# The first phase and attention of a vision block as one program, the first image ahead of the second

## The chip, the cores and the metric

One Trainium2 chip, eight cores, one program on each. Sixteen images are split into two per core, and the cores don't talk to each other. The metric is the device time in microseconds of the slowest core; "the time" of a kernel is the median of several executions.

## The reference

For each image of 56 x 56 pixels and 64 channels, in float32:

```
x  = x + dwconv3x3(x)                        # per channel, with bias
n  = layernorm(x);  q, k, v = n@Wq, n@Wk*s, n@Wv          (8 heads of 8)
lepe = dwconv5x5(v)
row attention:    softmax over the 56 pixels of a row    (+ mask_w), times v
column attention: softmax over the 56 pixels of a column (+ mask_h), times the row result
x  = x + (attention + lepe) @ Wo
x  = x + gelu(layernorm(x) @ W1) @ W2
```

## The kernel before

Everything is written out by hand: each engine has its own program, a list of instructions in a fixed order, and engines wait on semaphores. Four blocks follow each other, and between them all engines meet at barriers and the semaphores are cleared (`Alloc.close`).

**First phase**, `conv_phase("pos")`: band matrices are built on TensorE (PE), ScalarE (ACT) and VectorE (DVE) from the taps. PE makes the position convolution in 16 groups of four channels; DVE adds them to `total`. Then comes the layernorm over four **units**, an image's half each (u = 0, 1 the first image, 2, 3 the second): mean and shift (DVE), square (ACT), variance (DVE), root (ACT), reciprocal `flip` (DVE), `inverse` with a correction step (GpSimd, POOL), `scale` (DVE), `high` (ACT, bf16 part), `low` (DVE or POOL, the rest), two blocks of seven transposes on PE, and two copies out (ACT and DVE) into `xn`, which holds a normalised image with channels on partitions. Beside it, masks and weights are prepared, POOL clears the tiles of the first unit's keys and queries, and SyncE (SP) copies mask rows within SBUF (L310) and stores x1 in 16 DMAs (L1469).

**Attention**, `attention_phase`: 16 chunks of 14 lines, seven pairs of lines each (one for each half of the partitions), eight chunks by rows and eight by columns. A chunk pair is a unit of keys and queries, of which two sets of tiles exist (w = 0, 1). `project` (PE, L951), high and low parts (ACT L1121, DVE L1226), then DMAs spread them over eight heads (`fill_k` L754 and `fill_q` L761, six and four heads by SP, two and four by POOL). For each pair of lines: `scores` (L996), `line_max` (DVE L1245), after seven of them the transpose of the maxima, `negate` (ACT L1127), `fill_max` by DMA (L782); then the transposed scores `scores_t` (L1025, L1030), the exponential (ACT L1139), the products with the values (L1045) and their transposes. `first()` is a prologue that fills the pipeline for the first chunks; `body` is the loop. Before the first product, `first()` clears the key tile of unit 1 (ACT L1167), the query tile of unit 1 (POOL L904), sets ones, and builds the values (`build_vx`, L1153). ACT's order in it decides when the first negated maxima leave.

**Then** the 5 x 5 convolution of v, `conv_phase("lepe")`, and the MLP, `mlp_phase`. Every order of steps is written out by hand, as here for DVE in the first phase:

```
for step, u in ((center, 0), (center, 1), (finished, 0), (variance, 0), (center, 2), ...
                (turn_copy, 0), (flip, 3), (scale, 2), (scale, 3), (low_rest, 2), (turn_copy, 1),
                (low_rest, 3), (turn_copy, 2), (turn_copy, 3)):
    step(u)
```

Of the kernel before, what the change touches and what calls it, by code (L numbers as in the profile page):

```python
# [40 lines left out]
class Alloc:  # L41

    def __init__(self, nc, ctx, tag):
        self.nc, self.ctx, self.tag, self.sems = nc, ctx, tag, []
        ctx.callback(self.close)
# [61 lines left out]
class Taps:  # L107
# [3 lines left out]
    def __init__(self, al, R, taps_d, bias_d):  # L111
        self.R, self.D, self.taps_d, self.bias_d = R, 2 * R + 1, taps_d, bias_d
        self.name = n = f"r{R}_"
        self.tap3 = al.sb(n + "tap3", [96, C], BF16)
        self.pick = al.sb(n + "pick", [96, 6 * C // WB, WB], BF16)
        self.bsel = al.sb(n + "bsel", [96, RB, WB], BF16)

    def work_in(self, al):

        sb, sem, n = al.sb, al.sem, self.name  # L120
        work = sb(n + "work", [96, 6 * C], F32)
# [67 lines left out]
@dataclass(frozen=True)  # L189
class Image:  # L190
# [13 lines left out]
class AttentionSetup:  # L204

    def __init__(self, nc, ctx, shared, mask_d, w_d, b_d, ln_g, ln_b):
        self.shared = shared
        self.mask_d, self.w_d, self.b_d, self.ln_g, self.ln_b = mask_d, w_d, b_d, ln_g, ln_b
        al = Alloc(nc, ctx, "set")
# [18 lines left out]
        self.kx_clear, self.early_done = sem("kx_clear"), sem("early_done")  # L228
# [58 lines left out]
    def clear_banks(self, act, blank, banks):  # L287

        for ps in banks:
            act.activation(ps, blank[:, 0:1].to_broadcast([128, 512]), ACT.Copy).then_inc(self.banks_zero, 1)  # L290

# [68 lines left out]
    def weights(self, dve, banks, stage):  # L360
# [24 lines left out]
        elif stage == 2:  # L385
# [6 lines left out]
            done(carry(dve, self.ident_b[:, :], ident[:, :]))  # L392
# [179 lines left out]
def attention_phase(nc, tag, setup, xn, v_d, row_d, att_d, o_sb, o_out):  # L572
# [3 lines left out]
    with ExitStack() as ctx:  # L576
        al = Alloc(nc, ctx, tag)
        sb, sem = al.sb, al.sem
        k_hi2 = [sb(f"k_hi2{w}", [128, UW], BF16) for w in range(2)]
        k_lo2 = [sb(f"k_lo2{w}", [128, UW], BF16) for w in range(2)]  # L580
        q_unit = [setup.q_unit0[:, :], setup.shared.q_unit1]
        qk_hi = [sb(f"qk_hi{w}", [128, UW], BF16) for w in range(2)]
        qk_lo = [sb(f"qk_lo{w}", [128, UW], BF16) for w in range(2)]
        q_hilo = [sb(f"q_hilo{w}", [128, UW], BF16) for w in range(2)]
        kx, mvt = setup.shared.kx, setup.shared.mvt
        qx = [setup.shared.qx0, sb("qx1", [128, NH, UW], BF16)[:, :, :]]
        KX_ROW = [setup.shared.band_row, setup.shared.input_row]
        QX_ROW = [setup.shared.band_row, KXW]
        mneg = [sb(f"mneg{u}", [64, 2, L], BF16) for u in range(2)]
        vf = [sb(f"vf{u}", [128, PAIRS * C], F32) for u in range(2)]  # L590
        vx = setup.vx
        mm = [sb(f"mm{u}", [128, PAIRS * NH], BF16) for u in range(2)]
        prob = [sb(f"prob{t}", [128, NH, L], F32) for t in range(3)] + [setup.mask_f[0]]
        pvt = sb("pvt", [128, PVT, 2, 64], F32)
        rec = [sb(f"rec{u}", [128, PAIRS * NH], F32) for u in range(2)]
        ident, ident_b, both, mask_f, mt, bias, bv = setup.ident, setup.ident_b, setup.both, setup.mask_f, setup.mt, setup.bias, setup.bv
        w1, w2, w1v, w2v = setup.w1, setup.w2, setup.w1v, setup.w2v

        s_ps = [al.ps(f"s_ps{u}", [128, 512], F32) for u in range(2)]
        st_ps = [al.ps(f"st_ps{u}", [128, 512], F32) for u in range(2)]  # L600
        pvt_ps = al.ps("pvt_ps", [128, 2, 256], F32)
        pv_ps = al.ps("pv_ps", [128, 8 * 128], F32)
        pj = [al.ps("pj", [128, 512], F32)[:, :], pv_ps[:, 512:1024]]
        turned = s_ps[1][:, :].bitcast(BF16)[0:PAIRS * NH, 0:128]

        cleared = sem("cleared")
        x_clear, q_clear = sem("x_clear"), sem("q_clear")
        x_mask = sem("x_mask")
        kmask_in = setup.kmask_in
        pvt_clear = sem("pvt_clear")  # L610
        mvt_set = [sem(f"mvt_set{u}") for u in range(2)]
        ones_one, ones_set = sem("ones_one"), sem("ones_set")
        eyes = sem("eyes")
        kx_in = [sem(f"kx_in{w}") for w in range(2)]
        kx_in_sw = [sem(f"kx_in_sw{w}") for w in range(2)]
        qx_in = [sem(f"qx_in{w}") for w in range(2)]
        qx_in_sw = [sem(f"qx_in_sw{w}") for w in range(2)]
        qu_in = [sem(f"qu_in{w}") for w in range(2)]
        hq_in = [sem(f"hq_in{w}") for w in range(2)]
        k2_in = [sem(f"k2_in{w}") for w in range(2)]  # L620
        mx_first = sem("mx_first")
        mx_in = [sem(f"mx_in{u}") for u in range(2)]
        v_io = [sem(f"v_io{u}") for u in range(2)]
        qk_proj, v_proj = sem("qk_proj"), sem("v_proj")
        s_done, mt_done = sem("s_done"), sem("mt_done")
        st_done, pv_done = sem("st_done"), sem("pv_done")
        pvt_out, sel_done = sem("pvt_out"), sem("sel_done")
        qk_high, qk_low, exp_done = sem("qk_high"), sem("qk_low"), sem("exp_done")
        v_sb = sem("v_sb")
        max_done, neg_done = sem("max_done"), sem("neg_done")  # L630
        rec_done, norm_done = sem("rec_done"), sem("norm_done")
        vx_done = sem("vx_done")

        def lines(t):

            return (t if isinstance(t, bass.AP) else t[:, :]).rearrange("p (l q) -> p l q", q=L)

        def by_line(i, t):

            if i.rows:  # L640
                return t[:, 0:HALF].rearrange("p (l q) -> p l q", q=L)
            return t[:, 0:HALF].rearrange("p (q l) -> p l q", q=L)

        def chunk_tokens(dram, i, v, rows):

            if rows:
                return dram.rearrange("b (g l) q c -> (b g) q l c", l=LINES)[4 * i.at + v]
            return dram.rearrange("b q (g l) c -> b g q l c", l=LINES)[i.at, v]


        def loop(eng, body, first):

            first()
            for rows in (True, False):
                for at in range(B):
                    for v in range(4):
                        body(Image(at, rows), v)


        def cnt(i, v, per, plus):  # L660

            return i.n * (4 * per) + (v * per + plus)

        def chunk(i, v, d):

            q, v2 = divmod(v + d, 4)
            at = i.at + q
            if isinstance(at, int) and i.rows and at >= B:
                return Image(at - B, False), v2
            if isinstance(at, int) and not i.rows and at < 0:  # L670
                return Image(at + B, True), v2
            return Image(at, i.rows), v2

        def is_there(i, v):

            return i.rows or not i.known or i.at < B

        def is_first(i, v):

            return i.rows and i.known and i.at == 0 and v == 0  # L680

        def wait(eng, s, val):

            if val > 0:
                eng.wait_ge(s, val)


        def pair(i, v, j):

            return 28 * i.n + 7 * v + j  # L690

        def place(n):

            k, t = divmod(n, 4 * PAIRS)
            return Image(k % B, k < B), t // PAIRS, t % PAIRS

        def groups(pairs):

            return (pairs + 1) // 2

        def dma_count(i, v, per):

            return i.n * 2 * per + (v // 2 + 1) * per


        def unit_count(i, per, plus=0):

            return i.n * per + (per + plus)


        def projected(i, v, j):

            c, th = PROJECT_AT.get(j, (None, None))
            if v % 2 or c is None or not is_there(*chunk(i, v, 4 + c)):
                return None
            return (*chunk(i, v, 4 + c), th)

        def valued(i, v, j):

            c = VALUES_AT.get(j)  # L720
            if v % 2 == 0 or c is None:
                return None
# [1454 lines left out]
```

## Time and profile before

| | |
|---|---|
| median of three runs | 384.16 us (382.39 to 385.91) |
| profiled execution | 385.25 us, span of its slowest core 383.4 us |
| spans of the eight cores | 377.7 to 383.4 us |
| granted clock of TensorE, mean by core | 0.841 to 0.864 |
| busy in the span: PE, DVE, ACT, POOL | 290.5, 244.8, 245.9, 167.4 us |
| first phase | start to about 72 us |
| attention | about 74 to 279 us |
| second convolution and MLP | 282 us to the end |

Times in the profile count from the first instruction of the slowest core, core 1. A share of the span says little here, because the stages have different limits: the prologue of attention waits where its loop computes. A row of a timeline reads: start, duration, engine, line, operation, out<-in, shapes, count of merged instructions, and in brackets the idle time ahead of it with what ended it.

### The profile page before, as it was taken

The numbers are of one execution on the slowest core, as the hardware profiler recorded it, in microseconds if no ns is written. First come the engines' busy times: TensorE is split into PE (matmuls) and PEld (weight loads), VectorE is DVE, ScalarE is ACT, GpSimd is POOL, SyncE is SP. The second block draws the span as 40 slices with busy tenths as digits, with TensorE's granted clock in tenths as the row PEclk, the third lists the DMA queues.
The fourth block names the chain that finished last, engine by engine and source line by source line (L and its number), as shares of the span: only waits on it lengthen the run. The fifth ranks groups of instructions, "written<-read, shape, count | busy, mean of one in ns | idle before, by whom it ended". The sixth has DMA issues, their size and how long they took to land. (4 is left out here: it accounts for less than half of the span.)

```text
span 383.4 us, 13012 instructions; the slowest of 8 cores (377.7 to 383.4 us)
## 1 busy us (share of the span) xinstructions
PE 290.5 (76%) x5318; PEld 191.2 (50%) x5318; DVE 244.8 (64%) x457; ACT 245.9 (64%) x466; POOL 167.4 (44%) x229
## 2 busy tenths in 40 slices
PE   2986402555799998799659899999759794777984
PEld 2775402321456564455325445555447694545763
DVE  4959988576566667657626565562159497678721
ACT  5992944579286677877517657666459824366872
POOL 8599888253041323203104132311054892159970
PEclk9999855655689999999969999999955597659999
DMA  3961087326576747478857376732138709001112
GB/s 85 191 143 19 13 158 148 73 64 157 124 164 134 160 99 153 97 146 174 157 118 176 79 170 145 161 67 46 23 77 176 146 10 165 3 1 24 44 44 65
DMA packets 83965, 40.27 MB, mean 105 GB/s; under 512 B 74114, under 2 KB 77826, under 8 KB 83906
## 3 DMA queue, kind: packets, MB, share of 16 engines
q1 hardware_dynamic: 80734, 37.13, 47.3%
q0 software_dynamic: 2496, 2.20, 2.3%
q8 instruction: 42, 0.69, 0.8%
q10 hardware_dynamic: 676, 0.11, 0.2%
q14 instruction: 17, 0.14, 0.1%
HBM read 9.08 MB, written 8.03 MB: 45 GB/s over the span
## 5 line engine op out<-in xcount | busy, mean ns | idle before, releaser
L1245 DVE TENSOR_REDUCE att_mm<-att_s_ps 128x8 bf16<-128x448 f32 x112 | 69.2, 622 | 51.4 <-PE att_s_ps L996 48.5
L1139 ACT ACTIVATE att_prob<-att_st_ps 128x448 f32<-128x448 f32 x84 | 45.1, 543 | 31.4 <-PE att_st_ps L1030 30.4
L782 POOL DMA_DIRECT2D band_lo<-att_mneg x16 | 8.3, 524 | 86.0 <-ACT att_mneg L1127 78.4
L1045 PEld LDWEIGHTS att_pvt_ps<-att_prob,set_vx 128*18 128x18 f32 x1344 | 18.9, 99 | 27.9 <-ACT set_mask_f L1139 10.4
L1045 PE MATMUL att_pvt_ps<-att_prob,set_vx 128*18 128x56 f32 x1344 | 28.1, 218 | 5.9 <-ACT set_mask_f L1139 3.3
L1121 ACT ACTIVATE att_qk_hi<-att_pj,set_bias 128x392 bf16<-128x392 f32 x28 | 16.4, 587 | 18.8 <-PE att_pj L951 18.6
L1226 DVE SCALAR_TENSOR_TENSOR att_qk_lo<-att_pj,set_bias,att_qk_hi 128x392 bf16<-128x392 f32 x28 | 17.4, 622 | 17.3 <-ACT att_qk_hi L1121 17.3
L1153 ACT ACTIVATE set_vx<-att_vf 56x224 f32<-56x224 f32 x64 | 25.9, 404 | 2.0 <-DMA att_vf<-row_attention 0.8
L996 PE MATMUL att_s_ps<-band_hi,set_q_unit 120*56 120x448 bf16 x112 | 23.5, 420 | 3.7 <-ACT att_mneg L1127 1.9
L951 PE MATMUL att_pj<-xn,set_w 128*64 128x392 bf16 x112 | 18.0, 403 | 10.7 <-DVE att_qk_lo L1226 5.3
L1025 PE MATMUL att_st_ps<-band_hi,set_both 122*56 122x448 bf16 x112 | 21.4, 375 | 5.5 <-DMA band_hi<-att_mneg 5.5
L1604 PE MATMUL pos_tr_ps<-pos_ident_b,pos_hl 128*128 128x128 bf16 x56 | 6.5, 310 | 21.9 <-POOL pos_hl L1405 21.7
L996 PE MATMUL att_s_ps<-inputs 120*56 120x448 bf16 x112 | 21.4, 370 | 2.1 <-issue 2.1
L1161 ACT ACTIVATE att_pvt<-att_pvt_ps 128x224 f32<-128x224 f32 x56 | 19.9, 355 | 4.4 <-PE att_pvt_ps L1045 3.8
L1501 POOL TENSOR_TENSOR inputs<-inputs 128x480 bf16<-128x480 f32 x16 | 22.5, 1436 | 0.3
L1030 PE MATMUL att_st_ps<-band_lo,att_k_hi 128*56 128x448 bf16 x112 | 21.3, 372 | 0.0
L1030 PE MATMUL att_st_ps<-band_lo,att_k_lo 128*56 128x448 bf16 x112 | 21.2, 369 | 0.0
L1621 ACT ACTIVATE band_hi<-lepe_cv_ps 128x448 bf16<-128x448 f32 x32 | 16.9, 577 | 6.3 <-PE lepe_cv_ps L1564 6.3
L1025 PE MATMUL att_st_ps<-band_lo,set_both 122*56 122x448 bf16 x112 | 20.6, 358 | 0.0
L1564 PE MATMUL lepe_cv_ps<-keep_r_tap,keep_r_pick 96*128 96x64 bf16 x224 | 16.5, 241 | 5.0 <-PEq L50 4.7
L2018 ACT ACTIVATE mlp_ht<-mlp_h_ps,mlp_b 128x392 f32<-128x392 f32 x32 | 17.2, 582 | 4.8 <-PE mlp_h_ps L1949 4.4
L1030 PE MATMUL att_st_ps<-att_qx,att_k_hi 128*56 128x448 bf16 x112 | 20.2, 353 | 0.0
(238 smaller groups left out, 849.4 us busy)
## 6 DMA issues: line engine op xcount, KB each, us to landing
att_k_hi<-att_qk_hi SPq DMA_DIRECT2D x16, 196.0 KB, 3.5
att_k_lo<-att_qk_lo SPq DMA_DIRECT2D x16, 196.0 KB, 4.1
inputs<-band_hi SPq DMA_DIRECT2D x4, 686.0 KB
pos_total<-inputs SPq DMA_DIRECT2D x4, 448.0 KB, 5.9
inputs<-in_x SPq DMA_DIRECT2D x16, 105.0 KB, 3.6
inputs<-v_scratch SPq DMA_DIRECT2D x16, 105.0 KB, 3.4
x_scratch<-pos_total SPq DMA_DIRECT2D x16, 98.0 KB
att_q_hilo<-att_qk_hi SPq DMA_DIRECT2D x8, 196.0 KB, 3.0
```

The source lines that it names most:

```text
L951: ins = pe.matmul(bank(i, th)[cs, 0:HALF].rearrange("p (a b) -> p a b", b=PAIRS), w[:, cs], x, start=part == 0, stop=part == 1)
L996: ins = pe.matmul(s_ps[j % 2][64 * r:64 * r + L, 0:S8].rearrange("p (s k) -> p s k", k=L), q_unit[w][0:120, L * ln:L * ln + L], k[0:120, : ...
L1025: pe.matmul(out[rs], both[0:122, rs], mvt[u][0:122, j, :, :].rearrange("p s q -> p (s q)"), start=True, stop=False)
L1030: ins = pe.matmul(out[64 * r:64 * r + L].rearrange("p (s q) -> p s q", q=L), k[:, L * ln:L * ln + L], q[:, :, ln, :], start=False, stop=n ...
L1045: ins = pe.matmul(pvt_ps[32 * a:32 * a + 18, n % 2, 64 * h:64 * h + L], vx[v][:, at:at + 18], prob[n % 4][:, 4 * h + a, :], start=True, st ...
L1139: act.activation(out, src, ACT.Exp).then_inc(exp_done, 1)
L1153: act.activation(dst[rows_, :, :, h, r, 0:8], src[rows_, :, :, h, :], ACT.Copy).then_inc(vx_done, 1)
L1161: act.activation(pvt[:, n % PVT:n % PVT + 2, :, 0:L], pvt_ps[:, :, 0:128].rearrange("p n (h q) -> p n h q", q=64)[:, :, :, 0:L], ACT.Copy) ...
L1226: dve.scalar_tensor_tensor(qk_lo[w][:, cols].rearrange("p (l q) -> p l q", q=L), by_line(i, bank(i, th)), bias[:, 0:1], qk_hi[w][:, cols]. ...
L1245: dve.tensor_reduce(mm[v % 2][:, NH * j:NH * j + NH], s_ps[j % 2][:, 0:S8].rearrange("p (s k) -> p s k", k=L), AX.X, ALU.max).then_inc(max ...
L1501: pool.tensor_tensor(x_lo[:, cs].rearrange("p c n j -> p c (n j)"), x[:, :, :, :, cs].rearrange("p n s j c -> p c (n s j)"), x_hi[:, cs].r ...
L2018: act.activation(ht[v][:, f, HALF * h:HALF * h + HALF], h_ps[f][:, 0:HALF], ACT.Gelu, bias=b1[:, f:f + 1]).then_inc(gelu_done, 1)
```

## The change

Both phases are built as functions per engine and `run` chains them in one block: each engine goes from the first phase into attention as soon as its own list allows, and only semaphores order them. All allocations of both phases share one owner and are closed together after attention; that also holds for MLP's. The layernorm of the **first image** (units 0 and 1) stays in the first phase; the steps of the second image's units 2 and 3 move into the prologue `first()` of attention: shift, mean, variance and flip on DVE, square, root, high and copies on ACT, inverse, **scale** (was DVE's) and low part on POOL, the transposes (`turn`) on PE behind the early scores. `total`, `xc`, `hl`, `sq`, `st` and the taps no longer have tiles of their own but lie in attention's: `total` in the tiles of the second unit, `xc` and most of `hl` in its query tile `qx1`, one `hl` in `pvt`, `st` in `prob`; PSUM is shared likewise. That brings waits: projections wait for the copies of the first image (`rows_ready`), ACT and SP wait for x1 to be stored before they write unit 1's tiles (`stored`), POOL's memsets of `pvt` and `qx1` and ACT's clear of `pvt_ps` wait for the second image's turned tiles (`turned`). Clears of `kx[1]` and unit rows move ahead into the first phase on ACT; POOL's clears of the first unit's queries go behind `inverse(1)`; the mask copies for unit 1's keys (2 of L310) go behind the first unit's keys in SP's queue; the ones move from DVE to POOL; the copy of the identity is made once. The core of the diff:

```
+            setup.spread_masks(sp, ((1, 0), (1, 1)))          # SP, first(): behind keys_twice(0)
             store_v(i, 0)
             store_v(i, 1)
             sp.wait_ge(x_clear, 2)
+            front.rest.stored(sp)
             keys_and_units(i, 1)
...
-            pool.memset(qx[1] ..., 0.0).then_inc(q_clear, 1)
             fill_k(pool, i, 0, K_POOL, kx_in_sw)
+            ones(0)
+            ones(1)
+            pool.wait_ge(ones_one, 8)
+            pool.sem_inc(ones_set, 1)
+            front.rest.inverse(pool, 2)
+            front.rest.scale(pool, 2)
+            front.rest.inverse(pool, 3)
             fill_q(pool, i, 0, Q_POOL, qx_in_sw)
+            front.rest.low_part(pool, 2)
+            front.rest.scale(pool, 3)
+            front.rest.low_part(pool, 3)
+            front.rest.turned(pool)
+            pool.memset(pvt ..., 1.0).then_inc(pvt_clear, 1)
             pool.wait_ge(x_clear, 2)
             fill_k(pool, i, 1, K_POOL, kx_in_sw)
+            pool.memset(qx[1] ..., 0.0).then_inc(q_clear, 1)
+            pool.wait_ge(q_clear, 1)
...
+            front.rest.rows_ready(pe, 0)                       # PE, first()
             project 0, 1; project_v 0, 1
+            front.rest.rows_ready(pe, 1)
             project 2, 3; early scores of chunks 0 and 1, maxima(0)
+            front.rest.turn(pe, 1)
             pe.wait_ge(eyes, 1)
+            pe.wait_ge(st_clear, 2)
...
             high 0, 1                                          # ACT, first()
+            front.rest.rows_ready(act, 0)
+            clear(st_ps[0][:, :])
+            clear(st_ps[1][:, :])
+            front.rest.square(act, 2)
+            front.rest.square(act, 3)
+            front.rest.stored(act)
             high(i, 2, 0), high(i, 2, 1)
+            front.rest.root(act, 2)
             high(i, 3, 0), high(i, 3, 1)
+            front.rest.root(act, 3)
             act.activation(mneg..., ACT.Exp)
+            front.rest.high(act, 2)
+            front.rest.high(act, 3)
             negate(i, 0)
             act.wait_ge(mvt_set[0], PAIRS)
             fill_max(act, i, 0, mx_first)
             build_vx, chunks 0 and 1
+            front.rest.turn_copy(act, 2)
+            front.rest.turn_copy(act, 3)
+            front.rest.turned(act)
+            clear(pvt_ps[:, :, :]...)
             act.wait_ge(pvt_clear, 1)
...
             low 0, 1, memsets                                  # DVE, first()
+            front.rest.shift(dve, 2)
+            front.rest.mean(dve, 3)
+            front.rest.shift(dve, 3)
             values(i, 0), values(i, 1)
+            front.rest.variance(dve, 2)
+            front.rest.variance(dve, 3)
             low(i, 2), flip(2), low(i, 3), flip(3)
             line_max ..., in it mask_rows_t(dve, 1, 0) behind the first of chunk 1
+            for u in range(2, 4):
+                front.rest.turn_copy_second(dve, u)
```

Last steps of the first phase after the change, per engine: DVE mean and shift of 0 and 1, variances, flips, mean(2), scales, lows, copies; ACT unit rows of `q_unit1`, squares, roots, `masks_back`, the second `clear_keys`, highs, copies; POOL inverse(0), inverse(1), four `clear_heads`.

## Rows read from the trace of the kernel before

**Rows 1.** A window in mid-attention: busy (x instructions) by engine, PEclk, DMA, GB/s

```profile
120.00:240.00 120.00, 104.23 (x1972) 58.70 (x1968) 73.23 (x123) 81.05 (x184) 25.73 (x50) 0.97 0.67 141
```

**Rows 2.** Timeline of PE, 59 to 105 us

```profile
59.62 1.65 PE L1604 MATMUL pos_tr_ps<-pos_ident_b,pos_hl 128*128 128x128 bf16 x14 [16.98 <-POOL pos_hl L1405]
...
74.71 0.86 PE L951 MATMUL att_pj<-xn,set_w 128*64 128x392 bf16 x4 [3.62 <-DVE att_pv_ps L1265]
...
95.77 0.58 PE L996 MATMUL att_s_ps<-band_hi,set_q_unit 120*56 120x448 bf16 x2 [1.88 <-ACT att_mneg L1127]
...
99.62 0.59 PE L1025 MATMUL att_st_ps<-band_hi,set_both 122*56 122x448 bf16 x2
...
104.22 0.38 PE L996 MATMUL att_s_ps<-inputs 120*56 120x448 bf16 x2 [1.93 <-issue]
```

**Rows 3.** Timeline of DVE, end of the first convolution

```profile
34.68 0.64 DVE L99 TENSOR_TENSOR set_ident_b<-set_ident 128x128 bf16<-128x128 f32 x1
...
44.08 1.08 DVE L1748 TENSOR_REDUCE pos_st<-pos_total 128x14 f32<-128x896 f32 x1
```

**Rows 4.** Timeline of POOL, and of DVE beside it at 58 us

```profile
52.78 0.21 POOL L1526 TENSOR_SCALAR pos_st<-pos_st 128x14 f32<-128x14 f32 x1
...
54.01 0.21 POOL L1535 TENSOR_TENSOR pos_st<-pos_st 128x14 f32<-128x14 f32 x1
...
57.60 1.88 POOL L1405 TENSOR_TENSOR pos_hl<-pos_xc,pos_hl 128x896 bf16<-128x896 f32 x1
...
58.49 1.94 DVE L1766 TENSOR_TENSOR pos_xc<-pos_xc,pos_st 128x896 f32<-128x896 f32 x1
...
59.56 0.93 POOL L1526 TENSOR_SCALAR pos_st<-pos_st 128x14 f32<-128x14 f32 x1
...
74.39 5.33 POOL L904 MEMSET att_qx<- 128x6272 f32 x1 [7.13 <-POOLq L50]
...
106.07 1.12 POOL L782 DMA_DIRECT2D band_lo<-att_mneg  x2 [13.93 <-ACT att_mneg L1127]
...
367.95 3.33 POOL L1897 TENSOR_TENSOR mlp_x<-mlp_x,mlp_b 120x448 f32<-120x448 f32 x3
```

**Rows 5.** Timeline of ACT, 45 to 98 us, with one row of DVE

```profile
45.81 1.28 ACT L1656 ACT_TABLE_LOAD   x1
...
74.56 1.77 DVE L788 COPY band_lo<-set_mt 120x3136 bf16<-120x3136 bf16 x1
...
79.31 2.80 ACT L1167 ACTIVATE inputs<-set_blank 64x3136 f32<-64x3136 f32 x1
...
90.67 3.39 ACT L1153 ACTIVATE set_vx<-att_vf 56x224 f32<-56x224 f32 x8
...
93.96 1.48 ACT L315 ACTIVATE inputs<-set_ident 56x1568 bf16<-56x1568 f32 x1
...
95.81 1.62 ACTq L782 DMA_DIRECT2D band_hi<-att_mneg  x2
```

**Rows 6.** Timeline of SP's queue, and POOL's key DMAs

```profile
46.94 3.65 SPq L310 DMA_DIRECT2D inputs<-band_hi  x2
50.63 19.34 SPq L1469 DMA_DIRECT2D x_scratch<-pos_total  x16
...
91.06 1.09 POOL L754 DMA_DIRECT2D inputs<-att_qk_hi  x2 [0.97 <-ACT inputs L1167]
```

**Rows 7.** DMA issues, 60 to 100 us: count, KB each, median us to landing

```profile
inputs<-att_qk_hi POOLq DMA_DIRECT2D x2, 24.5 KB, 2.9
```

**Rows 8.** Timeline at the two later hand-overs

```profile
271.93 7.39 SPq L826 DMA_DIRECT2D attention<-keep_o_sb  x4
...
281.81 3.33 POOL L1479 MEMSET inputs<- 128x1920 f32 x2 [18.88 <-POOLq L50]
...
327.29 0.57 DVE L1415 COPY r_in<-lepe_tr_ps 128x784 bf16<-128x784 bf16 x1 [0.80 <-PE lepe_tr_ps L1604]
...
329.14 0.11 POOL L1904 MEMSET mlp_half<- 120x7 f32 x1 [10.07 <-POOLq L50]
```

More of the change, by code:

```diff
@@ L189 @@
 @dataclass(frozen=True)
+class Rest:
+    mean: object
+    shift: object
+    variance: object
+    flip: object
+    scale: object
+    turn_copy_second: object
+    inverse: object
+    low_part: object
+    turn: object
+    high: object
+    square: object
+    root: object
+    turn_copy: object
+    stored: object
+    rows_ready: object
+    turned: object
+@dataclass(frozen=True)
+class Programs:
+    sync: object
+    gpsimd: object
+    tensor: object
+    scalar: object
+    vector: object
+    rest: object = None
+@dataclass(frozen=True)
 class Image:
@@ new lines, in first @@
+        def first():
+            i = Image(0, True)
+            pe.wait_ge(cleared, 2)
+            front.rest.rows_ready(pe, 0)
+            for v in range(2):
+                for th in range(2):
+                    project(i, v, th)
+            for v in range(2):
+                project_v(i, v)
+            front.rest.rows_ready(pe, 1)
+            for v in range(2, 4):
+                for th in range(2):
+                    project(i, v, th)
+            pe.wait_ge(cleared, 6)
+            for v in range(2):
+                for j in range(PAIRS if v == 0 else S_EARLY):
+                    scores(i, v, j)
+                    if v == 1 and j in (1, 3):
+                        project_v(i, j // 2 + 2)
+                if v == 0:
+                    maxima(i, 0)
+            front.rest.turn(pe, 1)
+            pe.wait_ge(eyes, 1)
+            pe.wait_ge(st_clear, 2)
@@ new lines, in body @@
+        def body(i, v):
+            n1, n2 = chunk(i, v, 1), chunk(i, v, 2)
+            for j in range(PAIRS):
+                scores_t(i, v, j)
+                n = pair(i, v, j)
+                if n and n % 2 == 0:
+                    products(n // 2 - 1)
+                if j == MAXIMA_AT and is_there(*n1):
+                    maxima(*n1)
+                if j < PAIRS - S_EARLY:
+                    if is_there(*n1):
+                        scores(*n1, j + S_EARLY)
+                elif is_there(*n2):
+                    scores(*n2, j - (PAIRS - S_EARLY))
+                if j == TURN_AT and not is_first(i, v):
+                    turn_products(*chunk(i, v, -1))
+                if projected(i, v, j):
+                    project(*projected(i, v, j))
+                if valued(i, v, j):
+                    project_v(*valued(i, v, j))
@@ L1324, in conv_phase @@
+    return Programs(sync, gpsimd, tensor, scalar, vector)
+def conv_phase(nc, ctx, owner, tag, shared, taps, src_d, add_d, x1_d, xrt, tiles=None, setup=None, later=None, mlp=None,
+               add_stored=()):
     pos = setup is not None
@@ new lines, in high, with square @@
+    def high(act, u, part=0):
+        if pos:
+            act.wait_ge(xn_done, u + 1)
+        else:
+            act.wait_ge(conv_out, GROUPS // PARTS * (part + 1))
+        hi, lo, src = high_low(u, part)
+        act.activation(hi, src, ACT.Copy).then_inc(hi_done[part], 1)
+    def square(act, u):
+        act.wait_ge(xc_done, u + 1)
+        if u == 1:
+            act.wait_ge(later.split, later.SPLIT_STEPS)
+        if u == 3:
+            act.wait_ge(setup.read, 1)
+        act.activation(sq[u], xc[u], ACT.Square, scale=C ** -0.5).then_inc(sq_done, 1)
@@ new lines, in rows_ready, with turned @@
+    def rows_ready(eng, n):
+        if n < 2:
+            eng.wait_ge((xr_act, xr_dve)[n], 2)
+        else:
+            eng.wait_ge(xr_act, NU)
+            eng.wait_ge(xr_dve, NU)
+    def turned(eng):
+        eng.wait_ge(tr_done, 2 * NU)
+        eng.wait_ge(xr_act, NU)
+        eng.wait_ge(xr_dve, NU)
+    rest = Rest(mean, shift, variance, flip, scale, turn_copy_second, inverse, low, turn, high, square, root, turn_copy,
+                stored, rows_ready, turned) if pos else None
+    return Programs(sync, gpsimd, tensor, scalar, vector, rest)
```

2013 lines of the change are left out of this document (1018 added, 995 removed).

## The prediction

> **What bounds the kernel now.** The windows come first, because they tell which engine a gain must reach. From 120 to 240 us TensorE (PE) is busy 104.23 of 120 us at a granted clock of 0.97 of full [rows 1]: the change leaves that stretch alone, so it can only start earlier. I therefore read PE's timeline from the end of the position convolution, looking for the instant at which attention is released for good. The convolution's last group is added just ahead of the first mean at 44.08 [rows 3]. The first projection is at 74.71, the second chunk's second line at 95.77, the first transposed scores (L1025) at 99.62, and the first scores of the second unit at 104.22, after 1.93 us of idle time [rows 2]. After that no idle time of PE that long comes before the turn from rows to columns. So **104.22 is the mark**: what it moves by, everything up to the end of attention moves by. Between 44 and 104 us PE mostly waits for a serial path over VectorE (DVE), ScalarE (ACT) and GpSimd (POOL). Next I read these engines in that order to price each link, then SyncE's (SP's) queue, and at last the hand-overs between phases.
>
> The profiled execution took 385.25 us (a span of 383.4 and 1.85 around it), 1.09 above the median of the three runs, 384.16. The sum is made against 385.25 and the difference is carried over to the median.
>
> **Part 1: to the first projection.** One DVE copy, the identity in bf16, goes: 0.64 us [rows 3] in a stretch where DVE runs without a gap, so the mean of unit 0 starts at 43.4. Before the squares ACT finishes its mask rows, at 45.8 now and so 45.2 after, loads a table in 1.28 [rows 5] and writes the second unit's unit rows, moved here, 1.48 [rows 5]. The square of unit 0 starts near 48.2 and that of unit 1 ends near 50.1, at 0.95 each. DVE has both variances at 51.2. An inverse on POOL takes 52.78 to 54.22, 1.44 [rows 4]; two in a row behind the roots end near 54.9. DVE scales unit 0 by 54.1 and unit 1 by 56.0. ACT meanwhile copies the masks back (1.0) and clears half of the second unit's keys, 2.80 [rows 5], until 55.35; that clear is not hidden and costs about 1.2. High and low parts end at 58.5. 28 transposes at half clock, two blocks of 14 at 1.65 [rows 2], end near 61.0, the DVE copy and two small memsets near 61.75. **The first projection comes at 61.8, 12.9 us earlier than now.** What makes this is that two units wait here and not four, and that the hand-over of 2.5 us is gone.
>
> The four clears of the first unit's queries, the size of the one memset of 5.33 us [rows 4], now follow the inverses and end near 60.3; they are hidden, since POOL's next work, the keys, waits for the projections until 66.6. The 16 stores of x1 occupied SP from 50.63 to 69.97 [rows 6]. The two mask copies of 3.65 us of issue ahead of them [rows 6] go behind the first unit's keys. That leaves 0.69 + 1.57 MB instead of 2.06 + 1.57 MB; now 3.63 MB take from 46.9 to about 71.8, or 146 GB/s, so the shorter list ends near 62. SP is free before 66.6. If it weren't, each us would be lost in full.
>
> **Part 2: what is given back.** From 61.8 the first four projections repeat today's distances: all high parts at 66.6, the low parts at 67.5. Now DVE does the shift, mean and shift of units 2 and 3 (three at about 1.05) before the values, which come at 71.9 and 72.5, then two variances. Projections of the second pair start at 72.0, and the first root is at 74.9, the reciprocal at 75.9. PE's first scores are at about 77.3. From here **POOL is the path**, and this I worked out instruction by instruction. The trace has no scaling on POOL; the nearest rows are the low part of the same 896 elements, 1.88, and an addition with a broadcast input, 448 elements at 1.11 each, three in 3.33, so 2.2 [rows 4]. I take 2.1, nearer to the second, which also reads and writes f32. Rest of inverse 2 to 77.1; scale 79.2; inverse 3 (1.44) 80.65; its four query DMAs, about 0.5 each as the two key DMAs of 1.09 [rows 6], 82.6; low part 84.5; scale 86.6. ACT's high part of unit 3 ends at 87.6 and only behind it in ACT's order stands the negation of the first maxima. Maxima are there from 83.2, so ACT's queue costs them 4.4 us. The negation releases the second chunk's second line: **88.0 against 95.77 [rows 2], so 7.8 of the 12.9 are left.** ACT then issues the maxima's DMAs (1.62 [rows 5]), lands them about 91.8, builds the values for PE (3.39 [rows 5]) until 93.0, and only then takes the first turned tiles, to 94.6. PE's last seven transposes wait for that and end at 95.5. The body of attention starts there, 4.1 ahead of 99.62.
>
> The price is not yet all paid. POOL waits for the turned tiles (96.1), fills pvt with ones (1.18) and only then issues its two key DMAs of the second unit, which took 1.09 [rows 6] and land 2.9 us after issue [rows 7]: 96.1 + 1.2 + 1.1 + 2.6 = 101.0. **So the mark moves from 104.22 to 101.0: 3.2 us.** The clear of the second query tile, 5.33 [rows 4], is behind it on POOL, until 103.7, and delays only the maxima of the next chunk, now issued at 106.07 [rows 4], and the query fills: hidden, as nobody needs these before about 112. If that cover went it would be paid in full.
>
> SP's own keys of the second unit stand behind the two mask copies: first unit's queries to 77.5, its keys twice to 80.4, masks to 84.0, two stores of values to 87.3, keys to 91.1. Bytes from 77.5 until these keys and their unit rows have landed: 0.8 + 1.4 + 0.4 + 0.4 + 0.2 = 3.2 MB. At the 146 GB/s above that is 22 us, 99.4: hidden, with 1.6 us to spare.
>
> **Part 3: the hand-overs.** A hand-over with two allocations to close takes from the last store's issue at 279.32 to POOL at 281.81, 2.5 us; one with a single allocation from DVE's end at 327.86 to POOL at 329.14, 1.28 [rows 8]. That between attention and the second convolution now closes one. The most is 1.2. The closing clears all semaphores of both phases together, which no row prices; if that costs by the number the gain falls to 0.6. I take 0.9. The convolution and MLP behind it are as before.
>
> **Sum:** 3.2 + 0.9 = 4.1. 385.25 - 4.1 = 381.15, so against the median 384.16 - 4.1 = **380.1 us**.
>
> **A rule against it.** POOL's small operation took 0.93 instead of 0.21 beside a DVE scaling that had itself waited out a POOL operation of 1.88 [rows 4]: whoever waits goes first, and the other one's next instruction stands still. The new program puts one DVE copy of bf16 mask rows (1.77 [rows 5]) at 84.2, between POOL's low part and its second scale, which is on the path. The trace has no such copy beside a reading POOL. The Trainium skill, page SBUF — State Buffer, section Who interferes with whom, says that a copy can enter a mode that takes the port pair shared with GpSimd for a whole instruction, while a reduction or an instruction with one SBUF input never blocks it. By that rule the second scale ends 1.8 later and the sum is 4.1 - 1.8 = 2.3, thus 381.9; without it, it is 4.1.
>
> **The rivals.**
> **The mask copy blocks POOL.** The mechanism just told, from the rows of two-input instructions: 381.9. For it: the copy's time falls on a POOL boundary within 0.3 us. Against it: 0.4 us of drift either way takes it behind the scale, where there is slack.
> **DMA becomes the bound, and the kernel slower.** The mask copies were made in the idle time ahead and now share the 16 DMA engines with what releases PE. Keys of unit 1 land at 77.5 + 3.2 MB / rate. At 146 GB/s that is 99.4 and hidden; it decides from 136 GB/s (101.0), costs all of the gain at 117 GB/s (104.9), and at 100 GB/s lands at 109.5: 109.5 - 104.22 - 0.9 = 4.4 slower, 388.6. For it: a full queue holds SP itself, as the 19.34 us of 16 stores show [rows 6], so that masks would delay the issue of the keys too. Against: the part to move is smaller than today's list, 3.2 against 3.63 MB, and most of it goes from SBUF to SBUF in longer runs than the stores.
> **No gain at the mark.** PE's clock comes back later. Today it is half up to about 101 and full from there; at half clock a pair of scores ends after 0.58, at full 0.38 [rows 2]. Some 15 such steps at half clock, 0.2 each, take 3 of the 4.1: 383.1. Here too belongs that the change doesn't do what it says: second image's work stands in the first one's way, the mark stays at 104.22, and the hand-over alone is won, 384.16 - 0.9 = 383.3.
> **More than forecast.** If POOL scales at DVE's price, which is about 1.0 of the 1.94 beside it [rows 4], two scalings give back 2.1 us of the path, and the hand-over gives its full 1.2: 4.1 + 2.1 + 0.3 = 6.5, thus 377.7.
>
> **How the numbers follow.** Forecast, 378.3 to 381.5: 0.44, of which 0.26 lies below 380.3. Mask copy: 0.18. No gain at the mark: 0.11. DMA, slower: 0.13. More: 0.14. A change below about 1% (3.8 us) can't be told from none in this kernel. Faster by over 1% (under 380.3): 0.26 + 0.14 = 0.40. Within 1%: 0.18 + 0.18 + 0.11 = 0.47. Slower by over 1% (over 388.0): 0.13. The range reaches into the early case down to 376.5 and to 386.0 on the other side, over the two middle cases and the light end of the DMA case, and leaves 0.2 outside.
>
> **What the profile after should show.** The first projection near 62; first values on DVE at 72, not 69; POOL's chain of inverse, scale, inverse, four DMAs, low part, scale ending near 86.6, with ACT's negation right behind it; the first transposed scores near 95.5; second unit's scores at 101, released by POOL's key DMAs; a hand-over under 2 us at attention's end, and from the mark on the same distances as now. The prediction is wrong if POOL's two-input f32 work takes much more than 2.1, if SP still stands in the stores at 66.6, if keys from SP land after those of POOL, or if the first part's squares don't start until the unit rows have waited for something else.

## The result, and the profile after

The change makes the kernel 0.5% slower: little, but outside the noise of the runs. A ratio stands with its 95% interval.

| | before | after |
|---|---|---|
| median of 20 runs each | 384.35 us (382.18 to 385.91) | 386.2 us (384.45 to 388.35) |
| ratio | | 1.0051 [1.0032, 1.007] |
| profiled execution | 385.25 us, span 383.4 (core 1) | 386.88 us, span 385.1 (core 3) |

Forecast were 380.1 us and a range of 376.5 to 386.0. The prediction was wrong in sign, and the time lies 0.2 us above the range.

To see where it went, read five instants of each core and take the median over the eight cores, in us from the core's first instruction: the first projection, the first negation of maxima (ACT), the third values (DVE), the first transposed scores (the body of attention), the mark (PE's first scores of the second unit).

```
                  projection  negation  third values  scores_t   mark    time
before               74.78      95.55       98.15       99.71   103.74  384.35
after                62.92      86.95       96.55      101.69   106.06  386.2
```

The first projection is 11.9 us earlier and the negation still 8.6. **The third values are only 1.6 earlier, the body 2.0 later.** So 7 us are lost in one place, between the negation and the third values. PE's timeline, core 3, shows it:

```profile
61.77 0.87 PE L1037 MATMUL att_pj<-xn,set_w 128*64 128x392 bf16 x4 [0.83 <-DVE att_pv_ps L1364]
...
86.15 0.57 PE L1082 MATMUL att_s_ps<-band_hi,set_q_unit 120*56 120x448 bf16 x2 [3.90 <-ACT att_mneg L1218]
...
98.16 0.58 PE L1082 MATMUL att_s_ps<-band_hi,set_q_unit 120*56 120x448 bf16 x2 [8.82 <-DVE att_mm L1344]
...
102.12 0.58 PE L1111 MATMUL att_st_ps<-band_hi,set_both 122*56 122x448 bf16 x2
...
106.43 0.38 PE L1082 MATMUL att_s_ps<-inputs 120*56 120x448 bf16 x2 [1.75 <-DMA inputs<-att_second]
```

These rows answer to [rows 2]. Up to 88 us they are within 2 us of where the prediction put them. Then PE stands for 8.82 us and names a maximum of DVE. DVE's own timeline says what that maximum was queued behind:

```profile
82.83 1.78 DVE L854 COPY band_lo<-set_mt 120x3136 bf16<-120x3136 bf16 x1
86.77 0.62 DVE L1344 TENSOR_REDUCE att_mm<-att_s_ps 128x8 bf16<-128x448 f32 x1 [2.16 <-PE att_s_ps L1082]
87.89 0.62 DVE L1344 TENSOR_REDUCE att_mm<-att_s_ps 128x8 bf16<-128x448 f32 x1 [0.49 <-PE att_s_ps L1082]
96.95 0.62 DVE L1335 TENSOR_TENSOR att_vf<-att_pj,set_bv 128x448 f32<-128x448 f32 x1 [8.43 <-DMA v_scratch<-att_vf]
```

The third values overwrite the tile of the first (`vf[u]`, u = v % 2), so `values(2)` waits on `v_io` until `store_v(0)` has read it. That store is SP's. SP's queue after (answers to [rows 6]):

```profile
46.38 13.49 SPq L1577 DMA_DIRECT2D x_scratch<-att_second  x16
...
81.80 3.08 SPq L352 DMA_DIRECT2D inputs<-band_hi  x2
84.93 10.14 SPq L879 DMA_DIRECT2D v_scratch<-att_vf  x4
95.19 3.75 SPq L820 DMA_DIRECT2D inputs<-att_second  x6
```

and the same two things before, SP's stores and DVE's third values:

```profile
93.29 3.30 SPq L814 DMA_DIRECT2D v_scratch<-att_vf  x4
...
98.06 0.61 DVE L1236 TENSOR_TENSOR att_vf<-att_pj,set_bv 128x448 f32<-128x448 f32 x1
```

The same four stores took 3.30 us of issue before and 10.14 behind the two mask copies. Before, there was no idle time ahead of the third values at all. `values(2)` waits for the first two of the four, which are these:

```profile
84.93 5.72 SPq L879 DMA_DIRECT2D v_scratch<-att_vf  x2
```

They are issued by 90.65, DVE goes on at 96.95, 6.3 us later: they wait in the queue twice, to be issued and, once issued, for what is ahead of them. The DMA engines were not slow meanwhile. From 84 to 96 us the windows after (PE, PEld, DVE, ACT, POOL, PEclk, DMA share, GB/s) show 147 to 164 GB/s, no less than the 146 of my estimate, and a share of 0.18 in 96 to 100 us, when the backlog was gone and PE had only just been released.

```profile
84.00:88.00 4.00, 1.85 (x34) 1.33 (x36) 1.34 (x3) 1.10 (x2) 2.85 (x2) 0.50 0.81 154
88.00:92.00 4.00, 1.34 (x32) 0.86 (x28) 0.52 (x1) 2.37 (x6) 0.00 (x0) 0.77 0.82 164
92.00:96.00 4.00, 0.00 (x0) 0.00 (x0) 0.00 (x0) 0.86 (x3) 0.00 (x0) 0.65 0.75 147
96.00:100.00 4.00, 1.84 (x15) 1.46 (x16) 2.75 (x5) 0.36 (x1) 0.00 (x0) 0.50 0.18 56
```

From 92 to 96 us PE and DVE execute nothing at all. POOL and ACT at that time:

```profile
76.19 1.69 POOL L1907 TENSOR_TENSOR att_qx<-att_qx,att_prob 128x896 f32<-128x896 f32 x1
...
81.44 1.89 POOL L1509 TENSOR_TENSOR att_qx<-att_qx 128x896 bf16<-128x896 f32 x1
83.28 1.69 POOL L1907 TENSOR_TENSOR att_qx<-att_qx,att_prob 128x896 f32<-128x896 f32 x1
...
102.94 1.17 POOL L991 MEMSET att_pvt<- 128x1280 f32 x1 [15.03 <-DVE xn L1527]
104.05 1.13 POOL L820 DMA_DIRECT2D inputs<-att_second  x2
```

```profile
85.86 0.24 ACT L1218 ACTIVATE att_mneg<-att_s_ps 56x112 bf16<-56x112 bf16 x1
86.18 3.22 ACTq L848 DMA_DIRECT2D band_hi<-att_mneg  x2
89.51 3.40 ACT L1244 ACTIVATE set_vx<-att_vf 56x224 f32<-56x224 f32 x8 [3.41 <-issue]
```

POOL's last scaling ended at 84.97, ahead of the forecast 86.6, and the low part behind it at 87.91. Then POOL idled 15.03 us, until the late turn let it fill `pvt` and issue its keys, which landed at the mark. The hand-over behind attention, to compare with [rows 8]:

```profile
281.25 0.90 SPq L891 DMA_DIRECT2D attention<-keep_o_sb  x2
284.21 3.33 POOL L1584 MEMSET inputs<- 128x1920 f32 x2 [18.45 <-POOLq L52]
```

From the end of the last store's issue to POOL it takes 284.21 - 282.15 = 2.06 us against 2.49 before: 0.43 won. The sum closes: the mark 2.21 later, the hand-over 0.43 shorter, 385.25 + 2.21 - 0.43 = 387.0 against the profiled 386.88. It closes because two more differences of these two cores cancel: from the mark to the last store's issue it is 175.72 us against 175.10, and from POOL's start to the end of the span 100.89 against 101.59.

### The profile page after: what moved, and what is told of

Same layout as the page of the kernel before. It is cut to its first block and busy times, and to the rows that moved or that the text cites. A ratio compares the mean times of both kernels' runs of the same rounds, so it can differ in the third digit from the quotient of the medians.

```text
span 385.1 us, 12935 instructions; the slowest of 8 cores (380.6 to 385.1 us)
## 1 busy us (share of the span) xinstructions
PE 290.0 (75%) x5318; PEld 191.2 (50%) x5318; DVE 240.4 (62%) x445; ACT 246.3 (64%) x466; POOL 170.2 (44%) x239
## 5 line engine op out<-in xcount | busy, mean ns | idle before, releaser
L1116 PE MATMUL att_st_ps<-att_qx,att_second 128*56 128x448 bf16 x224 | 30.8, 352 | 0.0
L1676 PE MATMUL lepe_cv_ps<-keep_r_kept 96*128 96x64 bf16 x224 | 16.5, 240 | 4.5 <-PEq L52 4.3
L1230 ACT ACTIVATE set_mask_f<-att_st_ps 128x448 f32<-128x448 f32 x28 | 15.2, 545 | 7.0 <-PE att_st_ps L1116 6.7
L848 POOL DMA_DIRECT2D band_hi<-att_mneg x14 | 7.7, 553 | 26.8 <-ACT att_mneg L1218 22.3
L1212 ACT ACTIVATE att_qk_hi<-att_pj,set_bias 128x392 bf16<-128x392 f32 x14 | 8.2, 587 | 16.8 <-PE att_pj L1037 16.7
```

The source lines that it names most:

```text
L1116: ins = pe.matmul(out[64 * r:64 * r + L].rearrange("p (s q) -> p s q", q=L), k[:, L * ln:L * ln + L], q[:, :, ln, :], start=False, stop=n ...
L1230: act.activation(out, src, ACT.Exp).then_inc(exp_done, 1)
```

## The experiments

The theory after the result, **A**: what delays the third values is the landing of `store_v(0)`, and that is late because the two mask copies stand ahead of it in SP's queue. Rivals: **B**, the chain over POOL's scaling and ACT's order, which holds the negation back; **C**, POOL's own keys behind the turn, which release the mark. Four kernels ran first, against 384.85 us of before.

**e1, the mask copies behind the stores.** In attention's `first()` of SP:

```
-            setup.spread_masks(sp, ((1, 0), (1, 1)))
             store_v(i, 0)
             store_v(i, 1)
+            setup.spread_masks(sp, ((1, 0), (1, 1)))
```

> The changed kernel with one edit: SyncE issues the two mask copies of the second unit's keys behind the first two stores of values and no longer ahead of them. My theory now: these copies (1.4 MB) hold the queue, so the stores of values take 10.1 us to issue, and VectorE's third values wait 8.4 us for the first store before they may overwrite its tile; that pushes the early scores, the turn and the mark (the second unit's first scores on TensorE) to 106.4. Then the third values come at about 91.3 (next they wait for ScalarE to have built the first chunk's values) and not at 97, the mark at 100.7, and the time is 5 to 6 us below the changed kernel's 386.2, about 380.5. Rival, the GpSimd chain with ScalarE's high parts is the bound: no change, 386. Rival, the bytes and not their order count: the second unit's keys then land late behind the masks, the mark stays at 104 or later, 384 or more.

Measured: 383.82 us, 0.9989 [0.9965, 1.0013]; third values 92.08, body 97.81, mark 103.22. SP and DVE, core 0:

```profile
81.44 3.92 SPq L879 DMA_DIRECT2D v_scratch<-att_vf  x4
85.41 1.85 SPq L352 DMA_DIRECT2D inputs<-band_hi  x2
87.38 9.78 SPq L820 DMA_DIRECT2D inputs<-att_second  x6
...
92.55 0.62 DVE L1335 TENSOR_TENSOR att_vf<-att_pj,set_bv 128x448 f32<-128x448 f32 x1 [2.61 <-ACT set_vx L1244]
```

The stores are back to 3.92 us and no longer release DVE. But mark and time lie nearer to the rival of the bytes (104, 384) than to the theory (100.7, 380.5). Two things kept the gain at 2.8 us of mark. `values(2)` has a second wait, ACT's building of the first chunk's values (`vx_done`), which now ends last, and it starts later than it could, since ACT's own two DMAs ahead of it still take 3.12 us of issue, against 1.62 in the kernel before. And POOL's two keys, issued from 99.09 to 100.22, land 3.8 us after issue (median) and not 1.7 as in the changed kernel, so the mark, 103.49 on this core, is 3.27 behind them and not 1.25. The long issue itself moved to whatever came next behind the masks, SP's six keys, 9.78 us instead of 3.75; these were issued by 97.16 and are not what the mark waits for. So e1 alone shows that the stores release DVE no longer; what the place of the masks costs in all is measured by e2.

**e2, the mask copies where they were before**, ahead of the stores of x1:

```
 # SP, conv_phase:       sp.wait_ge(conv_out, GROUPS)
+                        setup.spread_masks(sp, ((1, 0), (1, 1)))
 # SP, attention first():
-            setup.spread_masks(sp, ((1, 0), (1, 1)))
```

> The changed kernel with the two mask copies back where they were, ahead of the 16 stores of x1. SyncE is in the stores until about 69 and not 60, so the first unit's keys start about 3 us later, of which TensorE feels at most 1 since its first scores start 3 us behind the keys' landing. By my theory the third values come at 91 to 92, the mark at 101, the time 380 to 381.5. If keys of the first unit are a bound instead, the first scores come 3 us later, and so does everything, 383 to 384. If the queue is not the cause, 386.

Measured: **380.8 us, 0.9915 [0.9884, 0.9946]**; third values 90.77, body 95.47, mark 99.95. That is 5.4 us below the changed kernel, and the body starts where the prediction had it (95.5). Core 3:

```profile
87.43 3.35 SPq L879 DMA_DIRECT2D v_scratch<-att_vf  x4
90.89 3.72 SPq L820 DMA_DIRECT2D inputs<-att_second  x6
...
92.69 0.62 DVE L1334 TENSOR_TENSOR att_vf<-att_pj,set_bv 128x448 f32<-128x448 f32 x1 [1.12 <-ACT set_vx L1243]
```

Both groups take what they took before, 3.35 and 3.72. The next releaser is ACT's building of values, 1.12 us. The copies cost nothing where they stand now: the first projection (62.91) and the negation (87.00) are where the changed kernel has them (62.92, 86.95), although SP is in the stores of x1 until 73.2 here and not 59.9.

**e3, the negation and its DMAs ahead of the second image's last `high`**, which removes B alone:

```
+            negate(i, 0)        # ahead of, not behind; fill_max with it
             front.rest.high(act, 3)
```

> The changed kernel with ScalarE's order altered: the negation of the first maxima and their DMA stand ahead of the high part of the last unit, which waits for GpSimd until 85.0 (the warming activation writes another tile). The negation comes at about 82 and not at 85.9. By my theory (the store of values in the queue is the bound) the third values still wait for the store until 97, and the time stays at 386. By the theory of my prediction, in which GpSimd's chain and ScalarE's order set the path, the early scores and all behind them come 4 us earlier, 382.

Measured: 387.45 us, 1.007 [1.0042, 1.0097]; negation 82.40 (4.5 earlier), third values 96.39, mark 105.77. ACT and DVE, core 3:

```profile
82.34 0.26 ACT L1218 ACTIVATE att_mneg<-att_s_ps 56x112 bf16<-56x112 bf16 x1 [3.03 <-PE att_s_ps L1090]
...
97.00 0.62 DVE L1335 TENSOR_TENSOR att_vf<-att_pj,set_bv 128x448 f32<-128x448 f32 x1 [10.90 <-issue]
```

The negation is 4.5 us earlier and gives nothing: it only makes DVE's idle time longer, from 8.43 to 10.90. B, on which the prediction spent most of its working, isn't what sets the end here.

**e4, own tiles for the third and fourth values.** The masks stay where the change put them, but the first image's chunks 2 and 3 write their values into the output tiles, idle until then:

```
+    vf = vf + [t[...].rearrange("p a j c -> p (a j c)") for t in o_sb]
+    def own(i, v): return v if i.rows and i.at == 0 else v % 2
 ...
+            if own(i, v) < 2 and not (i.at == 0 and v < 2):
                 wait(dve, vx_done, cnt(i, v, 4, -4))
                 wait(dve, v_io[u], dma_count(i, v, 32) - 32)
```

> The changed kernel with all DMAs in their places, but the third and fourth values go to tiles of their own (the idle output tiles), so that VectorE need not wait for the first stores. If the wait of VectorE for the store is what counts, the third values come at 88.5 and not at 97 and the last transposes at about 95. The second unit's keys from SyncE, however, are still issued only at 95.2 to 99.5 because the queue is full, and land near 102, so the mark is 102 to 102.5: about 4 us below the changed kernel, 382. If the queue's delay of the second unit's keys were the whole cause, nothing would change, 386; if it had no part, 380.5 as in the first run.

Measured: 383.59 us, 0.9961 [0.9938, 0.9984]; body 96.55, mark 102.17. Core 5:

```profile
86.96 9.29 SPq L884 DMA_DIRECT2D v_scratch<-att_vf  x4
90.43 0.61 DVE L1341 TENSOR_TENSOR keep_o_sb<-att_pj,set_bv 128x448 f32<-128x448 f32 x1
96.37 3.75 SPq L825 DMA_DIRECT2D inputs<-att_second  x6
```

The slow stores are still there (9.29 us), yet the third values start in the middle of them without a wait, and the body is 5.1 us earlier. So it is DVE's wait that costs, not the load on the DMA engines. The edit takes away both waits of `values(2)`, that for the stores and that for ACT's building; e1, which keeps the second, has the body 3.9 earlier, so about 3.9 of the 5.1 belong to the stores. Of the 5.1 us the mark keeps 3.9: SP's keys are issued only at 96.4 to 100.1 and the unit row behind them at 100.16, which lands 2.7 us later, at 102.9; the mark of this core is at 103.07.

The second four ran against 383.84 us of before.

**e5, e2 and POOL's keys ahead of the turn**, to price C:

```
+            pool.wait_ge(x_clear, 2)
+            fill_k(pool, i, 1, K_POOL, kx_in_sw)
             front.rest.turned(pool)
             pool.memset(pvt..., 1.0)
```

> The second run (masks early) with one more edit: GpSimd issues its two key DMAs of the second unit before it waits for the second image's turned tiles and fills pvt, and not behind. In the second run TensorE's first scores of the second unit came 1.1 us behind the end of these DMAs' issue plus 2 to 3 us of landing. If they are what sets the mark there, it now falls to the next limit, the order of TensorE itself (the body's start at 95.5 plus 2.7, so 98.2) or SyncE's unit rows (95.2 plus 2.7, 97.9): the mark moves from 99.95 to about 98.2 and the time from 380.8 to 379.2. If not, nothing moves.

Measured: **376.67 us, 0.9826 [0.9776, 0.9876]**; third values 89.17, body 93.74, mark 95.70. POOL and PE, core 1:

```profile
86.39 1.13 POOL L820 DMA_DIRECT2D inputs<-att_second  x2
...
94.00 1.16 POOL L992 MEMSET att_pvt<- 128x1280 f32 x1 [6.48 <-DVE xn L1526]
95.22 0.38 PE L1081 MATMUL att_s_ps<-inputs 120*56 120x448 bf16 x2
```

From body to mark it is 1.96 us instead of 4.48 in e2 (medians), and PE waits for no DMA at the mark. C was a real link, worth 2.5 us, more than the 1.75 expected. The mark moved by 4.25: the rest is a start earlier by 1.6 for which this edit has no reason (first projection 61.33 against 62.91; e6, with the same first phase, has 62.60). So about 1.6 us of the 376.67 may be luck of the start. This version is 1.7% faster than the kernel before, clear of the noise.

**e6, e5 with e3's edit:**

> The run before with, in addition, the negation of the first maxima and their DMA ahead of the last high part on ScalarE (the edit that did nothing while the queue was full: 387.45). With the queue free my theory is that the chain over GpSimd and ScalarE binds: negation 4 us earlier, building of values 2 us earlier since it waits for the last high part, third values 2 us earlier, mark about 96.5, time 377 to 378. If the edit does nothing here either, 379.2, and ScalarE's order never mattered.

Measured: 376.3 us, 0.9818 [0.9774, 0.9862]; negation 82.84 (2.6 earlier than e5), third values 89.06, mark 96.31. In time the runs show no difference to e5. ACT, core 0:

```profile
85.78 0.95 ACT L1791 ACTIVATE att_qx<-att_qx 128x896 bf16<-128x896 f32 x1 [2.84 <-POOL att_qx L1907]
86.64 3.39 ACT L1243 ACTIVATE set_vx<-att_vf 56x224 f32<-56x224 f32 x8
```

The third values hang on ACT's building, and this now stands behind the last `high`, which waits for POOL's scaling. Counted from the first projection, which comes 1.3 us later than in e5, the third values are 1.4 earlier and the mark 0.7. So B may be worth up to 0.7 us once the queue is free; with one profile of each kernel and starts that differ by 1.3 the runs can't tell.

**e7, half the dose.** One mask copy early, ahead of x1's stores, and one left where the change put it:

```
-            setup.spread_masks(sp, ((1, 0), (1, 1)))    # attention
+            setup.spread_masks(sp, ((1, 1),))
+                        setup.spread_masks(sp, ((1, 0),))   # first phase
```

> The changed kernel with one of the two mask copies ahead of the stores of x1 and one left behind the first unit's keys: half the dose, 0.7 MB. If the time follows the bytes that stand ahead of the stores of values, these take about 6.5 us to issue and not 10.1, the third values come near 92.5 (ScalarE's building holds them until 91.3 in any case), the mark near 102.5, 382.5 to 383. If it is the number of bytes beyond what fits the queue, all of the gain is there: mark 100, 381. If the place of either copy alone matters, 386.

Measured: 382.65 us, 0.9976 [0.9947, 1.0006]; third values 91.59, body 96.75, mark 101.28. Core 1:

```profile
81.32 1.49 SPq L352 DMA_DIRECT2D inputs<-band_hi  x1
82.86 8.29 SPq L879 DMA_DIRECT2D v_scratch<-att_vf  x4
...
92.81 0.63 DVE L1335 TENSOR_TENSOR att_vf<-att_pj,set_bv 128x448 f32<-128x448 f32 x1 [3.76 <-DMA v_scratch<-att_vf]
```

One copy ahead stretches the four stores to 8.29 us, two to 10.14, none leaves 3.35. The same wait stands ahead of DVE, 3.76 us instead of 8.43. The time is the expected one, but the steps are not in proportion: the stores take longer than the 6.5 expected, and of the 6.2 us that two copies cost at the body (101.69 against 95.47) one costs 1.3 (96.75), since the store's landing is then only a little behind the end of ACT's building. Half the load thus has an effect between none and all, and it is less than half.

**e8, the order alone, in the kernel before.** No joined program, no moved layernorm; only the two mask copies go from ahead of x1's stores to ahead of the stores of values:

```
             keys_twice(i, 0)
+            setup.spread_masks(sp, ((1, 0), (1, 1)))
             store_v(i, 0)
```

> The kernel before, with its barrier and its four units first, and only this part of the change: the two mask copies of the second unit's keys are issued behind the first unit's keys, ahead of the first stores of values. The first phase doesn't gain, since its copies were hidden behind the layernorm, which ends at 71.7. In attention the stores of values stretch from 3.3 to about 10 us of issue, the third values (98.1) wait for the first store until about 104 to 105, and the mark moves from 103.7 to about 110: 6 us slower, 390 to 391. If the other parts of the change (shared tiles, GpSimd's scaling) made it slow, this stays at 384.

Measured: **392.71 us, 1.0259 [1.0202, 1.0316]**; body 108.31, mark 112.06, which is 8.3 later than before. Core 3:

```profile
93.17 2.88 SPq L310 DMA_DIRECT2D inputs<-band_hi  x2
94.95 3.80 ACTq L782 DMA_DIRECT2D band_hi<-att_mneg  x2
96.09 9.31 SPq L814 DMA_DIRECT2D v_scratch<-att_vf  x4
...
107.14 0.62 DVE L1237 TENSOR_TENSOR att_vf<-att_pj,set_bv 128x448 f32<-128x448 f32 x1 [9.86 <-DMA v_scratch<-att_vf]
```

The same signature, 9.31 us of stores and 9.86 of idle DVE, appears in the old kernel by this one move. It costs 8.3 us at the mark where 6 were expected: the third values come at 106.57 (median), not at 104 to 105.

All ten kernels together, median mark and median time, sorted by mark:

```
          e5      e6      e2      e7      e4      e1    before    e3     after    e8
mark    95.70   96.31   99.95  101.28  102.17  103.22  103.74  105.77  106.06  112.06
time   376.67  376.3   380.8   382.65  383.59  383.82  384.35  387.45  386.2   392.71
```

Time less mark lies between 280.0 and 281.7 in each, while the marks span 16 us. To within 1.7 us, what happens ahead of the mark is all there is to explain.

## Why the prediction was wrong, step by step

- **Part 1, the first projection at 61.8.** Right within about 1 us: 61.77 on the profiled core, but 62.92 in the median of the cores, so 11.9 us earlier and not 12.9. The x1 stores took 13.49 us, ended at 59.87 and kept nobody waiting.
- **The chain on POOL.** Right in order, and shorter than forecast: a scaling took 1.69, not 2.1, and the first began at 76.19, not 77.1. The last ended at 84.97 instead of 86.6 and the second chunk's second line came at 86.15 instead of 88.0. Part of the earlier beginning is a slip in the sum: low parts at 67.5 and three operations of 1.05 make 70.7 for the first values, not 71.9, and 70.45 was measured. But in the changed kernel the chain isn't the path behind that line (e3).
- **The failed step** is in SP's paragraph: "masks to 84.0, two stores of values to 87.3, keys to 91.1", and then "hidden". The masks ended at 84.88, near enough; the stores ended at 95.07 and the keys at 98.94. Two errors are in it. The stores were priced at the 3.3 us of issue that they take in the kernel before, where no mask copies stand ahead of them. And of the queue only its last entry, the keys, was asked when it lands and who waits; the stores in the middle have a waiter too, the third values on DVE, behind which stand the maxima, PE's early scores, the turn, and POOL's keys. The prediction's own rate would have shown most of it: the bytes up to the two stores that DVE waits for are 0.8 + 1.4 + 0.2 = 2.4 MB, and 77.5 + 2.4 MB at 146 GB/s is 93.9, an estimate, against 96.95 measured, while DVE had done all that stood ahead of the third values by 88.51. That lost 6.6 us at the body, 102.12 for 95.5. e2 takes it back (body 95.47, and 380.8 us where 380.1 were forecast), e4 shows that the wait carries it, e7 gives a part of it, e8 makes it in the old kernel.
- **POOL's keys behind turn and `pvt`.** The link is right: `pvt` at 102.94, keys issued from 104.05 to 105.18, the mark at 106.43, and e5, which takes them out of the path, gains 2.5. The landing was priced too high: the keys landed 1.7 us after issue (median), not the 2.9 of [rows 7], so from their issue's end to the mark it is 1.25 us and not 2.6. This error hid 1.35 us of the loss.
- **The hand-over, 0.9.** Mis-sized: 0.43. That is a little less than even its lower case, 0.6, in which the closing costs by the number of semaphores; that this is the reason is not shown.
- **The rival of DMA, slower.** It named the right mechanism, a list of bytes with the masks in it and a queue that holds SP, but gave it the wrong waiter. For the keys, which it priced, its own condition (under 136 GB/s) was not met: every window from 84 to 96 us shows 147 or more. The waiter in the middle of the list was hit at that rate already. By its size the result lies within 1% of before, to which the prediction gave 0.47, but none of the cases that it counted there happened. The Trainium skill, page DMA: Bandwidth & Descriptors, section Issuing engines are not separate DMA queues, says that the sequencer's time to initiate a DMA is usually small relative to the DMA itself. It isn't small here: the first two stores held SP for 5.72 us and landed 6.3 us after that, so the two are of a size. The same section says that DMAs of different engines run on the same 16 engines and interleave; ACT's two DMAs are in line with that: they took 3.22 us of issue at 86.18 beside SP's and 1.62 in e2.
- **The rule against it, a copy that blocks POOL.** Its condition was met: DVE's mask copy ran from 82.83 to 84.61 and POOL's scale started inside it, at 83.28. It took 1.69 us, as the one at 76.19 did without a copy beside it, and the copy 1.78, as the 1.77 of [rows 5]. So neither blocked the other here. The Trainium skill, page SBUF — State Buffer, section Who interferes with whom, says that a copy can enter a mode that takes the shared port pair; this trace shows no sign of it. It tests this copy only. The kernel before has a shorter one of the same line with over one and a half times its rate, 1792 elements in 0.62 us against 3136 in 1.78, and beside that one POOL was idle (core 1):

```profile
83.16 0.62 DVE L788 COPY band_hi<-set_mt 120x1792 bf16<-120x1792 bf16 x1
```

- **No gain at the mark, PE's clock.** From the mark to the start of the second convolution it is 175.6 us after and 176.4 before (medians of the cores), of which 0.43 is the hand-over: nothing is lost behind the mark.

## What to carry to other kernels

When a transfer is moved within a queue, ask of every entry that it is moved ahead of who waits for its landing, also of stores, since a store is what frees a tile for its next writer. A queue that has slack at one time has none at another: the copies cost nothing ahead of 16 stores that nobody waited for, and 2.6% ahead of four whose tile was wanted. And sum the bytes ahead of every entry that has a waiter, not only of the last.

## What the runs showed of the hardware

- **Issue of a DMA stretches behind large ones.** Four stores: 3.30 us before, 3.35 in e2; behind one mask copy 8.29, behind two 9.29 to 10.14 (slowest cores; over all cores 6.38 to 8.29 and 8.35 to 10.14). Six keys: 3.75 behind the stores, 9.78 right behind the masks (e1). The two mask copies themselves are issued in 1.85 (e1) to 3.39 us (e4) in attention (slowest cores); who comes next pays.
- **It reaches ACT's own queue.** Its two DMAs took 1.62 us in before and e2, 3.22 after, 3.12 in e1, 3.80 in e8. Whether the limit is one of bytes, of descriptors or of something that both queues share stays open; no run varied these by themselves. Between the issue of the first two stores and their landing lie 6.3 us, in which the DMA engines moved 137 GB/s, so what was under way at 90.65 is, by estimate, at most 0.9 MB: later transfers are in these bytes too.
- **Clock.** In the changed kernel the mean granted clock was 0.50 of full, its lower level, from 84 to 88 us, 0.77 from 88 to 92 and 0.65 from 92 to 96, between the two levels, and 0.50 again from 96 to 100. PE was busy for 1.85, 1.34, 0 and 1.84 us of these. From the body to the mark it then took 4.4 us against 4.0 before (medians), and behind the mark nothing was lost, so this stall cost little more than itself.
